# The second retention rebuilt: heads by row and column tiles of TensorE, variance by product, centred W2

**Profile.** The page is one execution under the profiler, slowest core; times in us unless marked ns, Lnnn a source line. Parts: engine busy times, 40 slices in busy tenths (PEclk is TensorE's granted clock), DMA queues, the critical chain, the costliest instruction groups (busy, mean ns, idle before and its releaser), DMA issues. The chain is left out here.

```text
span 1623.1 us, 32441 instructions
## 1 busy us (share of the span) xinstructions
PE 1312.2 (81%) x9090; PEld 1125.7 (69%) x9091; DVE 1037.2 (64%) x3441; ACT 773.3 (48%) x1548; POOL 695.0 (43%) x929
## 2 busy tenths in 40 slices
PE   3998999987288888829999899989559999999900
PEld 2887777776178787815766666666449999999900
DVE  1788788876355555516777677767646666666548
ACT  1454445443254444415654554545135555555447
POOL 0034454344446666630144334344534444444456
PEclk9999999998599989968999999999679999999955
DMA  6111111100222222232212111200121111111155
GB/s 200 34 51 38 49 37 32 54 26 27 72 63 74 75 72 76 64 103 65 67 58 82 36 41 37 65 26 22 33 73 55 55 54 54 55 54 54 37 161 163
DMA packets 124134, 101.27 MB, mean 62 GB/s; under 512 B 15138, under 2 KB 110498, under 8 KB 123618
## 3 DMA queue, kind: packets, MB, share of 16 engines
q1 hardware_dynamic: 96466, 59.72, 13.2%
q0 software_dynamic: 17280, 35.56, 6.1%
q10 hardware_dynamic: 10320, 5.19, 1.1%
HBM read 60.69 MB, written 43.94 MB: 64 GB/s over the span
## 5 line engine op out<-in xcount | busy, mean ns | idle before, releaser
L952 POOL DMA_INDIRECT expert_out<-e_ysb,e_idx x284 | 288.9, 1017 | 98.1 <-issue 97.5
L1099 PE MATMUL bank<-e_x_hi,e_w_hi 128*128 128x256 f32 x852 | 257.4, 302 | 8.9 <-issue 4.0
L1099 PE MATMUL bank<-e_x_lo,e_w_hi 128*128 128x256 f32 x852 | 245.7, 288 | 6.3 <-issue 6.3
L1099 PE MATMUL bank<-e_x_hi,e_w_lo 128*128 128x256 f32 x852 | 245.8, 288 | 3.2 <-issue 3.0
L1109 PE MATMUL bank<-w_dn,e_h 128*128 x1704 | 222.5, 282 | 17.4 <-ACT e_ysb L986 14.6
L1070 DVE TENSOR_TENSOR e_h<-bank,e_sgl 128x512 f32<-128x512 f32 x213 | 146.8, 690 | 138.9 <-PE bank L1099 76.1
L1109 PEld LDWEIGHTS bank<-w_dn,e_h 128*128 128x128 f32 x1704 | 209.8, 198 | 20.6 <-issue 20.4
L978 ACT ACTIVATE e_sgl<-bank 128x512 f32<-128x512 f32 x213 | 127.9, 601 | 113.0 <-PE bank L1099 89.4
L1099 PEld LDWEIGHTS bank<-e_x_hi,e_w_hi 128*128 128x128 f32 x852 | 167.4, 196 | 13.1 <-issue 9.0
L1099 PEld LDWEIGHTS bank<-e_x_lo,e_w_hi 128*128 128x128 f32 x852 | 167.6, 197 | 10.3 <-issue 10.3
L1099 PEld LDWEIGHTS bank<-e_x_hi,e_w_lo 128*128 128x128 f32 x852 | 167.3, 196 | 5.6 <-issue 5.6
(11 more groups left out here) (261 smaller groups left out, 2710.9 us busy)
## 6 DMA issues: line engine op xcount, KB each, us to landing
e_xg<-scattered SPq DMA_DIRECT2D x142, 129.0 KB, 2.0
b_cy<-expert_out SPq DMA_DIRECT2D x32, 256.0 KB, 3.1
f_cy<-expert_out SPq DMA_DIRECT2D x32, 256.0 KB, 2.9
expert_out<-e_ysb,e_idx POOLq DMA_INDIRECT x284
a_xb<-in_x SPq DMA_DIRECT2D x16, 256.0 KB
out<-f_x ACTq DMA_DIRECT2D x16, 256.0 KB, 2.3
scattered<-in_spare SPq DMA_DIRECT2D x2, 1032.0 KB
scattered<-in_spare SPq DMA_DIRECT2D x16, 129.0 KB
```

The source lines that it names most:

```text
L952: nc.gpsimd.indirect_dma_start(out=expert_out, out_offset=bass.IndirectOffsetOnAxis(ap=idx[d.slot][:, i:i + 1], axis=0), in_=ysb[d.slot][: ...
L1099: mm = nc.tensor.matmul(banks[bank_of(j, c)][:, i * ROWS:(i + 1) * ROWS], w_[c.slot][:, g, f:f + P], x_[c.slot][:], start=(k == 0), stop=( ...
```

**Timings so far.**

- median of 3 runs: 1624.32 us (1622.43 to 1625.7)
- the profiled execution's own time, its span: 1625.11 us, 1623.1 us
- busy over the span: TensorE 1312.2 us (81%), VectorE 1037.2 (64%), ScalarE 773.3 (48%), GpSimd 695.0 (43%)
- 740 to 1160 us, about the second retention: TensorE busy 49.11 of the first 50 us, 34.56 of the last 40
- 700 to 740 us, the way into it: TensorE 10.82 of 40 us, granted clock 0.53

**Computes.**

```python
xh = x.reshape(B, S, 8, 16)                       # 8 heads of 16
q, k, v = (einsum('bshd,hde->bshe', xh, W) for W in (Wq, Wk, Wv))
scores = einsum('bnhd,bmhd->bhnm', q, k) * D[None]  # D: causal decay gamma_h ** (n - m)
ret = einsum('bhnm,bmhd->bnhd', scores, v)
ret = (ret - mean(ret)) * rsqrt(var(ret) + 1e-5)    # per head
ret = ret.reshape(B, S, 128) * gn_w + gn_b
gated = x @ W1
out = (gated * sigmoid(gated) + ret) @ W2
x = layernorm(x + out)
```

**Patch.** Heads are taken in four groups of two. For the scores each group has its own 32 rows of the array, with q copied only twice (even and odd heads, `m_par`) and four banks `B[0]` to `B[3]` to write to. The outputs come out by head dimension instead of by token: each group writes 32 partitions of `O`, and `vz` holds v with zeros between, so that the two heads of a group add up into one 32-column stationary operand. The three states are summed in `U` beforehand, all masked at once. The variance is a product of the squares with the head mask; its inverse root comes back by head dimension through a product with the identity (`yb`), and the result is scaled by `oT = T1 * oc`. W2 is centred over its columns in the set-up, and gn_w and gn_b are folded into `w_2g` and a bias row kept in two parts (`gb_hi`, `gb_lo`); `CenteredNorm` then needs no mean. The gate `sgT` and the normalized outputs go into the W2 product separately. The logits of this layer are no longer kept, and some semaphores are made once for all phases. The diff shows the lines put in; those taken out, but for the buffers, are in the kernel above.

```diff
+class CenteredNorm:
+    def __init__(self, name, sb, sem):
...
+    def squares(self, act, r, t, there):
+        act.wait_ge(there, t.n + 1)
+        wait_count(act, self.var_there, t.n)
+        nc.scalar.activation(self.sq[:], r[:], ACT.Square, scale=float(D) ** -0.5).then_inc(self.sq_there, 1)
+    def reduce(self, dve, t):
+        dve.wait_ge(self.sq_there, t.n + 1)
+        nc.vector.tensor_reduce(self.var[t.odd][:], self.sq[:], AX.X, ALU.add).then_inc(self.var_there, 1)
+    def power(self, pool, t):
+        pool.wait_ge(self.var_there, t.n + 1)
+        self.powed.start(pool, t)
+        self.powed.link(nc.gpsimd.tensor_tensor(self.ve[:], self.var[t.odd][:], self.eps[:], ALU.add))
+        self.powed.end()
+        nc.gpsimd.tensor_tensor(self.rstd[t.odd][:], self.ve[:], c_half[:, 0:CH], ALU.pow).then_inc(self.inv, 1)
+    def apply(self, act, r, to, t, done):
+        act.wait_ge(self.inv, t.n + 1)
+        for c in range(CH):
+            last = nc.scalar.activation(to[:, c, :], r[:, c, :], ACT.Copy, scale=self.rstd[t.odd][:, c:c + 1])
+        last.then_inc(done, 1)
...
-        qx = [sb(f"qx{i}", [P, CH, H1, P]) for i in range(2)]
-        kt = [sb(f"kt{i}", [P, CH - 1, P]) for i in range(2)]
-        v = [sb(f"v{i}", [P, CH, P]) for i in range(2)]
-        sT = [sb(f"sT{i}", [P, H1, P]) for i in range(2)]
-        S = [sb(f"S{i}", [P, P]) for i in range(2)]
+        qx = [sb(f"qx{i}", [P, CH, 2, P]) for i in range(2)]
+        kt = sb("kt", [P, CH - 1, P])
+        vz = [sb(f"vz{i}", [P, CH, 4, 3, DH1]) for i in range(2)]
+        sT = [sb(f"sT{i}", [P, 4, 4, P]) for i in range(2)]
+        S = sb("S", [P, CH - 1, P])
...
-        norm = Norm("n", sb, sem)
-        router = Router("r", sb, sem, w_r)
+        norm = CenteredNorm("n", sb, sem)
+        router = Router("r", sb, sem, w_r, False)
...
-        T0, T1, S0, S1, U, O, A0, A1 = psum
-        LG, RK = U[:, 256:256 + CH * E], U[:, 384:384 + CH * E + E]
-        CHT = CH * H1
+        T0, T1, U, O = psum[0:4]
+        B = psum[4:8]
+        LG, RK = U[:, 384:384 + CH * E], U[:, 416:416 + CH * E + E]
+        VB = O[:, 0:CH * H1]
...
+            nc.scalar.copy(w_v[:], B[0][:, 0:P]).then_inc(wv_there, 1)
+            act.wait_ge(w2_mm, 1)
+            nc.scalar.copy(w_2[:], B[1][:, 0:P]).then_inc(w2_there, 1)
+            nc.scalar.activation(w_2g[:], B[1][:, 0:P], ACT.Copy, scale=g_w[:, 0:1]).then_inc(w2_there, 1)
+            act.wait_ge(gb_mm, 1)
+            nc.scalar.copy(gb_hi[:], B[2][0:1, 0:D]).then_inc(gb_hi_there, 1)
+            act.wait_ge(zero_there, 2)
...
                     nc.scalar.copy(router.xT[:], T0[:, :]).then_inc(router.xT_there, 1)
                 if b:
                     act.wait_ge(g_mm, b.n + 1)
+                    wait_count(act, y_mm, b.n - 1)
+                    nc.scalar.activation(sgT[b.odd][:], T1[:, :], ACT.Silu).then_inc(sg_there, 1)
                 if a:
                     act.wait_ge(xT_mm, a.n + 1)
                     nc.scalar.copy(xT[a.odd][:], T0[:, :]).then_inc(xT_ev, 1)
                     nc.scalar.copy(xres[:, bass.ds(a.n * CH, CH), :], xb[a.odd][:]).then_inc(x2_kept, 1)
                 if d:
                     act.wait_ge(x3_there, d.n + 1)
                     nc.scalar.copy(xres[:, bass.ds(d.n * CH, CH), :], x3[d.odd][:, :, 0:D]).then_inc(x3_kept, 1)
                     router.copy_rows(act, d, x3_there)
+                if c:
+                    act.wait_ge(root.chain.sem, InverseRoot.LINKS * c.n + InverseRoot.LINKS)
+                    wait_count(act, ex_mm, c.n)
+                    nc.scalar.copy(yb[:].rearrange("p (n d) -> p n d", d=DH1),
+                                   root.y[:].unsqueeze(2).to_broadcast([P, CH * H1, DH1])).then_inc(yb_there, 1)
                 if a:
                     act.wait_ge(qr_there, a.n + 1)
+                    for k in range(2):
+                        li = nc.scalar.activation(qx[a.odd][:, :, k, :],
                                                   qr[a.odd][:].rearrange("p (c t) -> p c t", c=CH),
+                                                  ACT.Copy, scale=m_par[:, k:k + 1])
                     li.then_inc(qx_there, 1)
                     act.wait_ge(v_mm, a.n + 1)
+                    nc.scalar.copy(vz[a.odd][:].rearrange("p c g k d -> p (c g) k d")[:, :, 0:3:2, :],
+                                   B[2][:].rearrange("p (n k d) -> p n k d", k=2, d=DH1)).then_inc(v_ev, 1)
                     act.wait_ge(kt_mm, a.n + 1)
+                    nc.scalar.copy(kt[:], B[3][:, 0:(CH - 1) * P].rearrange("p (c k) -> p c k", c=CH - 1)
                                    ).then_inc(kt_ev, 1)
                 if b:
                     act.wait_ge(o_mm, b.n + 1)
+                    wait_count(act, var_mm, b.n)
+                    nc.scalar.activation(osq[:], O[:, :], ACT.Square).then_inc(sq_there, 1)
+                    wait_count(act, oT_there, b.n)
+                    nc.scalar.copy(oc[:], O[:, :]).then_inc(oc_there, 1)
+                if c:
+                    norm.squares(act, r, c, r_there)
                     wait_count(act, router.sent[c.odd], SCATTERS * c.half)
                     wait_count(act, x3_kept, c.n - 1)
...
         @block.vector
         def _(dve):
+            def masked_scores(b, h):
+                dve.wait_ge(sc_mm, 2 * b.n + h + 1)
+                for g in range(4):
+                    nc.vector.tensor_tensor(sT[h][:, g, :, :], B[g][:].rearrange("p (n t) -> p n t", n=4),
                                             c_causal[:].unsqueeze(1).to_broadcast([P, 4, P]),
                                             ALU.mult).then_inc(sT_there, 1)
                 if a and isinstance(a.n, int) and a.n == 0:
                     dve.wait_ge(s_w, n_w)
                 if z:
                     comb.weights(dve, z)
                 if b:
+                    masked_scores(b, 0)
+                    dve.wait_ge(U_mm, b.n + 1)
+                    nc.vector.tensor_tensor(S[:], U[:, 0:(CH - 1) * P].rearrange("p (c n) -> p c n", n=P),
+                                            m_blk[:].unsqueeze(1).to_broadcast([P, CH - 1, P]),
+                                            ALU.mult).then_inc(S_there, 1)
+                if c:
+                    dve.wait_ge(var_mm, c.n + 1)
+                    nc.vector.tensor_scalar(var[:], VB, 1.0 / DH1, LN_EPS, ALU.mult, ALU.add).then_inc(var_there, 1)
+                    dve.wait_ge(var_there, c.n + 1)
                     root.compute(dve, var, c)
+                if b:
+                    masked_scores(b, 1)
+                if d:
+                    router.choose(dve, LG, d)
+                if c:
+                    dve.wait_ge(ex_mm, c.n + 1)
                     dve.wait_ge(oc_there, c.n + 1)
+                    nc.vector.tensor_tensor(oT[:], T1[:, :], oc[:], ALU.mult).then_inc(oT_there, 1)
                 if a:
                     dve.wait_ge(qk_mm, a.n + 1)
+                    nc.vector.tensor_tensor(qr[a.odd][:], B[0][:], t_q[:], ALU.mult).then_inc(qr_there, 1)
+                    nc.vector.tensor_tensor(kT[a.odd][:], B[1][:], t_k[:], ALU.mult).then_inc(kT_there, 1)
+                if d:
+                    router.rows_of(dve, RK, d)
                 if c:
                     dve.wait_ge(y_mm, c.n + 1)
                     dve.wait_ge(x2_kept, c.n + 1)
...
                     wait_count(dve, x3_there, c.n)
                     nc.vector.tensor_tensor(r[:], T0[:].rearrange("p (c d) -> p c d", c=CH),
                                             xres[:, bass.ds(c.n * CH, CH), :], ALU.add).then_inc(r_there, 1)
                 if y:
                     wait_count(dve, x2_there, y.n - 1)
+                    comb.sum(dve, y)
+                if c:
+                    norm.reduce(dve, c)
+                if y:
+                    comb.norm.statistics(dve, comb.r[y.odd], y)
+            dve.wait_ge(s_w, n_w)
+            nc.vector.tensor_scalar(ones_r[:], c_ident[0:1, :], 0.0, 1.0, ALU.mult, ALU.add).then_inc(set_there, 1)
+            dve.wait_ge(gb_hi_there, 1)
+            nc.vector.tensor_tensor(gb_lo[:], B[2][0:1, 0:D], gb_hi[:].bitcast(F32), ALU.subtract
+                                    ).then_inc(set_there, 1)
             run_steps(dve, first, last, SEQS, lags, body)
             tiles.table(dve)
...
         def _(pe):
             pe.wait_ge(s_w, n_w)
+            nc.tensor.matmul(B[0][:, 0:P], w_vT[:], c_center[:], start=True, stop=True).then_inc(wv_mm, 1)
+            nc.tensor.matmul(B[1][:, 0:P], w_2T[:], c_mean[:], start=True, stop=True).then_inc(w2_mm, 1)
             pe.wait_ge(wv_there, 1)
+            pe.wait_ge(w2_there, 2)
+            nc.tensor.matmul(B[2][0:1, 0:D], g_b[:], w_2[:], start=True, stop=True).then_inc(gb_mm, 1)
+            pe.wait_ge(set_there, 2)
+            def scores(b, h):
+                for cc in range(2):
+                    c = 2 * h + cc
+                    for g in range(4):
```

(160 more changed lines are left out.)

143 lines of the change are left out of this document (27 added, 116 removed).

**Outcome.** Slower: a run takes 0.84% more time than it did.

| | before | after |
|---|---|---|
| median (lowest to highest of 15 runs) | 1625.25 us (1615.37 to 1628.38) | 1637.4 us (1627.49 to 1646.28) |
| ratio after / before, 95% interval | | 1.0084 (1.0059 to 1.0108) |
| profiled execution, its span | 1625.11 us, 1623.1 us | 1649.88 us, 1648.1 us |
| last instruction of the second retention | 1188.4 us | 1213.7 us |
| a step of its pipeline | 27.3 us | 29.05 us |

The kernel became slower, by about 0.8%, and the whole difference of the two profiled executions lies in the second retention. A step is here the time from a sequence's first mask product to the next sequence's, the mean of nine steps, the sixth to the fifteenth. The profiled execution of after is one of its slower ones.

The account below looks back on a forecast made before the run. TensorE was taken to bound the second retention; 24.4 - 15.7 + 4.3 + 5.8 gave it 18.8 us. With the chain then setting 23.3 us a sequence, 3.7 x 16 = 59 us less gave 1,565 us, range 1,530 to 1,612.

Parts of the forecast that it names:

- the chain: Second retention: masks, root, expansion, gating, W2 product, residual, second combine, norm, next step's transposes; expected to fill the step, 23.3 us.
- The four tiles run side by side, about threefold: New scores and outputs on TensorE: 5.8 us a sequence at threefold overlap, 4.4 if fully side by side, 17.5 one by one.
- TensorE would need 18.8 us a step and VectorE 17.5: Second retention, per sequence: TensorE falls from 24.4 to 18.8 us, VectorE from 20.1 to about 17.5.
- ScalarE's six copies: Second retention: ScalarE loses six of eight head copies, 3.7 us a sequence.
- TensorE sets the pace before, so what it loses the kernel gains: Second retention before: TensorE busy 24.4 of 27 us a sequence; the change was to save 3.7 us a sequence.
- VectorE would idle 5 to 6 us a step in the chain: Second retention after: VectorE idles some 5 to 6 us a step, waiting for ranks and the W2 product.
- The way to slower: Tiles of scores and outputs run one after another: TensorE needs 30.5 us, time near 1,680 us; chance of slower 0.10.

**Why the prediction was wrong.**

The main cause: while GpSimd issues the second router's eight indirect scatters of a sequence, TensorE's semaphore updates reach the other engines up to 5 us late and TensorE itself stalls, and the changed kernel puts the chain of a step through just that place. With these scatters moved behind the pipeline a step of the changed kernel takes 22.7 us instead of 29.05, and one of the kernel before 23.9 instead of 27.3. With the scatters left in the pipeline, but in two bursts of four with the norms' powers between them, the changed kernel takes 1582.8 us beside 1641.3 of the kernel before, 0.961 of it. As it was changed, it takes 1637.4 against 1625.25, 1.0084 of it. (The step of 29.05 us is that of an execution of 1649.88 us; from the difference to the median, over 16 steps, one would estimate some 0.8 us less.)

Point by point:

- *The four tiles run side by side, about threefold.* Right, though no row of the kernel before showed it. Sixteen records of 256 columns took 1.15 us at the full clock, where four of 512 had taken 1.88 to 1.98: 4096 columns in 1.15 us against 2048, 3.3 to 3.4 times the rate. Without the scatters in the way, scores and outputs took 2.7 us each of TensorE a sequence, 5.4 together, against 5.8 predicted. The Trainium skill ("TensorE: Matmul & The Clock Gate", Part 3) states 3.07 times for four row tiles of 512 columns; the trace agrees in kind.
- *TensorE would need 18.8 us a step and VectorE 17.5.* Right: 19.4 and 17.3 without the scatters. With them VectorE still took 17.5; TensorE showed 23.1, being at half clock for 11 us of a step and in its stalls. (ScalarE's six copies, put at 3.7 us, are 3.8 by their row; nothing hangs on it.)
- *TensorE sets the pace before, so what it loses the kernel gains.* Wrong in size. Of the 27.3 us only 23.9 were TensorE's own pace; 3.4 were the scatters' doing. Without the scatters in the way the change was worth 1.25 us a step, not 3.7.
- *VectorE would idle 5 to 6 us a step in the chain.* This is the step that failed. It is so without the scatters (22.7 - 17.3 = 5.4 us). With them VectorE idled 11.5 us: 4.1 in a wait for the scores' second half, whose update came 1.1 to 4.8 us after the end of the product, and 6.4 in its other waits for TensorE. Without the scatters all its waits for TensorE came to 4.1 us. The wait could be read ahead of the change: in the kernel before, VectorE waited 44.9 us in ten steps, up to 4.9 us at a time, for a semaphore that the profile could put down to no engine. It was passed over because VectorE was not what bound that kernel. The change made TensorE short and laid masks, inverse root, expansion and gating one behind the other, so a wait that had been slack became part of the step.
- *The way to slower was that the tiles run one after another.* They did not; the kernel became slower by another way, by 12 us and not by 56.

What the clock did: TensorE idles 2 us a step before the transposes of the second router, and it stood at 1.2 GHz for 11.0 us of a step where it had been 3.4. With two needless products in that gap this fell to 6.5 us, but the kernel took 1647.8 us, no less, and the step stayed at 28.8 us. With the scatters moved behind the pipeline, and nothing done for the clock, it fell to 4.6 us. So most of the time at half clock went with the scatters, and it is not what made the step long.

Open: by what path the scatters hold TensorE's updates back. Eight plain stores of the same rows in their place, issued by ScalarE, did not do it, but these were out in 3.7 us where the scatters take 10. That instructions were being fetched is ruled out, as no instruction packet moved between 905 and 1093 us, where every step has the wait. It is open whether the two bursts help by being shorter or by lying earlier in the step: from 936 to 1057 us the scores' second half then ends about 1.9 us behind the last scatter. Whether the kernel before would also gain from two bursts was not tried, so how much of the 0.961 is owed to the rebuilt products is not shown. And while the scatters run, part of the semaphore updates leave no record, so whether the recording has a share in the lateness is not settled.

**What to carry to other kernels.**

A wait that the profile can put down to nobody, and that comes back at one place of each step, is a cost that the next change may move onto the path: ask what else runs just then before counting on slack. Before relieving the engine that looks full, see whether its step is as long as its busy time: here TensorE was busy 24.8 of 27.3 us, and the step lost 3.4 us when another engine's DMA issues were moved. And where long runs of indirect DMA issues share a step with a chain through TensorE, try them in shorter bursts and at another place of the step: in the changed kernel the order on GpSimd alone turned 1.0084 of the kernel before into 0.961.

**What the runs showed of the hardware.**

While GpSimd ran eight indirect scatters, one every 1.26 us, the updates of TensorE's products that ended more than some 3 us (changed kernel) or 6 us (kernel before) into the run were recorded up to 5.0 us late; in the kernel before several came at once about 1.4 us after the last scatter had ended. Nearly all recorded updates of ScalarE and VectorE came about 0.01 us after their instruction's end. But between 735 and 1100 us of the changed kernel about 42 of ScalarE's 186 updates, 75 of VectorE's 535 and 16 of TensorE's 184 left no record, and with the scatters behind the pipeline each left one; so that the other engines' updates are all in time is not shown. With runs of four scatters the delay was at most 1.7 us. Eight plain DMA issues in a row held ScalarE's own queue for 3.9 us.
